# Local attention heads taken two at a time, with their 64-row score matmuls alternating between the two halves of the array

**Profile.** The page is one execution under the profiler, slowest core; times in us unless marked ns, Lnnn a source line. Parts: engine busy times, 40 slices in busy tenths (PEclk is TensorE's granted clock), DMA queues, the critical chain, the costliest instruction groups (busy, mean ns, idle before and its releaser), DMA issues. The chain is left out here.

```text
span 407.0 us, 6056 instructions; the slowest of 8 cores (404.1 to 407.3 us)
## 1 busy us (share of the span) xinstructions
PE 351.7 (86%) x1935; PEld 290.8 (71%) x1935; DVE 313.1 (77%) x765; ACT 241.7 (59%) x494; POOL 157.4 (39%) x90
## 2 busy tenths in 40 slices
PE   0358869699899999999999999999984697999896
PEld 0357757578688888788888888788863576778684
DVE  1975566744666788998999799978797779698974
ACT  3556565631778667777777868769774435254410
POOL 0073353511044414642574245746727215053300
PEclk9998999999999999999999999999999599699999
DMA  8997370200002490260234023322322770502001
GB/s 187 291 283 292 113 197 2 103 2 0 1 2 103 112 302 3 102 183 3 78 105 172 12 94 114 121 89 103 105 103 104 277 241 0 206 2 103 0 2 52
DMA packets 12127, 44.36 MB, mean 109 GB/s; under 512 B 1088, under 2 KB 4160, under 8 KB 8640
## 3 DMA queue, kind: packets, MB, share of 16 engines
q1 hardware_dynamic: 10944, 39.78, 29.7%
q10 hardware_dynamic: 1152, 4.19, 3.6%
HBM read 43.45 MB, written 0.52 MB: 108 GB/s over the span
## 5 line engine op out<-in xcount | busy, mean ns | idle before, releaser
L137 POOL TENSOR_TENSOR w_lo<-w_raw,w_hi 128x1024 fp32r<-128x1024 f32 (+1 forms) x39 | 92.2, 2374 | 84.6 <-ACT w_hi L125 84.6
L690 PE MATMUL side<-w_hi,hT_hi 128*128 128x512 f32 (+3 forms) x152 | 42.7, 406 | 7.8 <-DVE hT_lo L1002 6.6
L638 ACT ACTIVATE prob<-prob,negmax 128x256 f32<-128x256 f32 (+1 forms) x60 | 33.5, 561 | 16.7 <-DVE negmax L1099 15.9
L125 ACT ACTIVATE w_hi<-w_raw 128x1024 fp32r<-128x1024 f32 (+1 forms) x40 | 39.9, 1010 | 5.1 <-DMA w_raw<-wq 4.0
L690 PE MATMUL side<-w_lo,hT_hi 128*128 128x512 f32 (+3 forms) x152 | 39.2, 383 | 0.0
L1099 DVE CUSTOM_DVE_ANT_0 prob<-ps_s,mask_sb 128x256 f32<-128x256 f32 (+1 forms) x60 | 28.5, 487 | 13.7 <-PE ps_s L834 12.0
L690 PE MATMUL side<-w_hi,hT_lo 128*128 128x512 f32 (+3 forms) x152 | 37.7, 371 | 0.0
L458 POOL TENSOR_TENSOR k_tok<-rope_parts 128x512 f32<-128x512 f32 (+1 forms) x12 | 14.5, 1211 | 55.4 <-DVE rope_parts L924 55.4
L690 PEld LDWEIGHTS side<-w_hi,hT_hi 128*128 128x128 f32 x152 | 26.6, 204 | 12.1 <-DVE hT_lo L1002 7.0
L708 PE MATMUL side<-ident,xg 128*128 128x128 f32 x64 | 12.7, 325 | 23.8 <-ACT xg L503 15.3
L690 PEld LDWEIGHTS side<-w_lo,hT_hi 128*128 128x128 f32 x152 | 29.1, 203 | 4.9
(11 more groups left out here) (200 smaller groups left out, 963.6 us busy)
## 6 DMA issues: line engine op xcount, KB each, us to landing
xg<-x_groups SPq DMA_DIRECT2D x16, 256.0 KB, 8.8
w_raw<-wo SPq DMA_DIRECT2D x4, 1024.0 KB, 4.8
w_raw<-wq SPq DMA_DIRECT2D x3, 1024.0 KB, 9.7
w_raw<-wk SPq DMA_DIRECT2D x3, 1024.0 KB, 9.6
w_raw<-wv SPq DMA_DIRECT2D x3, 1024.0 KB, 4.8
w_late_raw<-wd SPq DMA_DIRECT2D x3, 1024.0 KB, 7.0
w_mod<-wmod SPq DMA_DIRECT2D x4, 512.0 KB, 9.4
rope_sb<-wmod ACTq DMA_DIRECT2D x4, 512.0 KB, 3.8
```

The source lines that it names most:

```text
L125: self.nc.scalar.activation(self.parts(u)[0][:, part, 0:n], raw[:, part, 0:n], ACT.Copy).then_inc(self.hi_done, 1)
L137: self.nc.gpsimd.tensor_tensor(self.parts(u)[1][:, part, 0:n], self.raw_place(u)[0][:, part, 0:n], f32(self.parts(u)[0][:, part, 0:n]), AL ...
L638: nc.scalar.activation(row, row, ACT.Exp, bias=negmax[:, c:c + 1], scale=-1.0, accum_out=den[:, c:c + 1]).then_inc(exped, 1)
L690: last = nc.tensor.matmul(out, left[a][:, c, left_cols], right[b][:, c, right_cols], start=(k == 0), stop=(k == 3 * n_chunks - 1))
```

**Timings so far.**

| | before |
|---|---|
| time, median of 3 runs | 408.47 us (408.37 to 409.85) |
| profiled execution, slowest core | 407.3 us (cores from 404.1 to 407.3 us) |
| PE busy over the span | 351.7 us, 86%, x1935 |
| DVE busy | 313.1 us, 77%, x765 |
| ACT busy | 241.7 us, 59%, x494 |
| POOL busy | 157.4 us, 39%, x90 |
| granted TensorE clock, median of each die | 0.968 and 0.970 |

**Computes.**

```python
def sliding_window_attention_blockwise(q, k, v, window_size):
    for start in range(0, L, block):
        ks, ke = max(0, start - window_size // 2), min(start + block, L)
        s = jnp.einsum('bhqd,bhkd->bhqk', q[:, :, start:ke], k[:, :, ks:ke]) * scale
        s = jnp.where(qi >= ki, s, -jnp.inf)
        a = jax.nn.softmax(s, axis=-1)
        outs.append(jnp.einsum('bhqk,bhkd->bhqd', a, v[:, :, ks:ke]))
...
ql, qg = (q[:, :LOCAL_HEADS], q[:, LOCAL_HEADS:])
out_local = sliding_window_attention_blockwise(ql, kl, vl, WINDOW)
out = jnp.concatenate([out_local, out_global], axis=1)
return jnp.einsum('blp,hp->blh', out, Wo) + bo
```

**Patch.** The loop goes over 15 pairs of heads instead of 30 heads. The scores of one query tile are computed for both heads together, their matmuls alternating between rows 0 to 63 and rows 64 to 127, each head with its own bank. The weights of both heads are turned in three groups (four blocks, four blocks, two blocks) instead of twice four and one, and the values of both heads go to one bank, which one ScalarE copy of 128x512 reads instead of two of 64x256. `prob` keeps two buffers, one for each head of the pair, so one pair's scores follow straight on the pair before; the split weights `pt_hi` and `pt_lo` have one buffer for the pair. The side units are placed two to a pair, one between the scores of the two query tiles and one after them, and the order of the K, Q, V and O units follows from it.

```diff
+GLOBAL_SIDE = {-1: [("V", 0, 2)], G_STEPS - 2: [("TK", 0)], G_STEPS - 1: [("TQ", 0)]}
...
+PAIRS = LOCAL_HEADS // 2
+
+PAIR_UNITS = [[("K", 1, 0), ("K", 1, 1)], [("K", 1, 2), ("Q", 1, 0)], [("Q", 1, 1), ("V", 1, 0)], [("V", 1, 1), ("V", 1, 2)],
+              [("K", 2, 0), ("K", 2, 1)], [("K", 2, 2), ("Q", 2, 0)], [("Q", 2, 1), ("V", 2, 0)], [("V", 2, 1), ("V", 2, 2)],
+              [("K", 3, 0), ("K", 3, 1)], [("K", 3, 2), ("Q", 3, 0)], [("Q", 3, 1), ("O", 0, 0)], [("O", 0, 1), ("V", 3, 0)],
+              [("V", 3, 1), ("V", 3, 2)], [("O", 1, 0), ("O", 1, 1)], [("O", 2, 0), ("O", 2, 1)]]
+
+
+def first_units(j):
+
+    return ([("TK", j + 1)] if j + 1 < PAIRS else []) + PAIR_UNITS[j][:1]
+
+
+def second_units(j):
+
+    return ([("TQ", j + 1)] if j + 1 < PAIRS else []) + PAIR_UNITS[j][1:] + {13: [("MR", 0)], 14: [("AG",)]}.get(j, [])
...
+SPLIT_OUTPUT = [slice(p, p + 2) for p in range(0, 12, 2)] + [slice(p, p + 1) for p in (12, 13, 14)]
...
-        pt_hi = sb("pt_hi", [P, 2, 5 * P], F32R)
-        pt_lo = sb("pt_lo", [P, 2, 5 * P], F32R)
-        aT = sb("aT", [P, 2, 4, OWN * P])
-        half = sb("half", [P, OWN * P])
-        aT_hi = sb("aT_hi", [P, 4, OWN * P], F32R)
-        aT_lo = sb("aT_lo", [P, 4, OWN * P], F32R)
+        pt_hi = sb("pt_hi", [P, 10 * P], F32R)
+        pt_lo = sb("pt_lo", [P, 10 * P], F32R)
+        both = sb("both", [P, 2, OWN * P])
+        aT = sb("aT", [P, 4, OWN * P])
+        aT_hi = sb("aT_hi", [P, 2, 4, OWN * P], F32R)
+        aT_lo = sb("aT_lo", [P, 2, 4, OWN * P], F32R)
...
+        TURNED_TO = [(0, slice(0, 4 * P)), (1, slice(4 * P, 8 * P)), (0, slice(8 * P, 10 * P))]
+
+        def turned_bank(k):
+
+            i, cols = TURNED_TO[k]
+            return ps_p[i][:, 0:cols.stop - cols.start], cols
...
+                def output_copied(pair):
+
+                    act.wait_ge(pv_done, pair + 1)
+                    if pair > 0:
+                        act.wait_ge(a_done, 2 * pair)
+                    nc.scalar.activation(both[:, :, :], ps_o[:, :].rearrange("p (h n) -> p h n", h=2), ACT.Copy).then_inc(a_copied, 1)
...
+                for j in range(PAIRS):
+                    splits = PAIR_SPLITS[j]
+                    if j > 0:
+                        weights_high(j - 1, 0)
+                        weights_high(j - 1, 1)
+                    if j > 1:
+                        output_copied(j - 2)
+                    exponents(j, 0, 0)
+                    exponents(j, 0, 1)
+                    for u in first_units(j):
                         side(u)
+                    if j > 0:
+                        weights_high(j - 1, 2)
+                    divide(j, 0)
+                    divide(j, 1)
+                    exponents(j, 1, 0)
+                    exponents(j, 1, 1)
+                    for u in second_units(j):
                         side(u)
+                    for pairs in outputs_of(j - 2):
+                        outputs_high(pairs)
+                    for name, h, u in splits:
                         w.high(act, name, (side_done, NUMBER[u] + 1), (h,))
+                    for i in (2 * j, 2 * j + 1):
+                        if i in LOAD_MODS:
+                            load_mod(LOAD_MODS[i])
...
-                def head_scores(i):
-                    _, _, pair, p0 = head(i)
-                    rows = slice(p0, p0 + D)
-                    pe.wait_ge(side_read, NUMBER["TQ", pair] + 1)
-                    for qt in range(OWN):
-                        width = (2 + qt) * P
-                        if i > 0:
-                            pe.wait_ge(row_max, 2 * (i - 1) + qt + 1)
-                        for m, (a, b) in enumerate(((q_hi, k_hi), (q_hi, k_lo), (q_lo, k_hi))):
-                            last = nc.tensor.matmul(ps_s[qt][:, 0:width], a[rows, pair % 2, qt * P:(qt + 1) * P], b[rows, pair % 2, 0:width],
+                def pair_scores(j, qt):
+
+                    width = (2 + qt) * P
+                    if qt == 0:
+                        pe.wait_ge(side_read, NUMBER["TQ", j] + 1)
+                    if j > 0 or qt == 1:
+                        pe.wait_ge(row_max, 4 * j + 2 * qt)
+                    for m, (a, b) in enumerate(((q_hi, k_hi), (q_hi, k_lo), (q_lo, k_hi))):
+                        for hd in range(2):
+                            rows = slice(hd * D, hd * D + D)
+                            last = nc.tensor.matmul(ps_s[hd][:, 0:width], a[rows, j % 2, qt * P:(qt + 1) * P], b[rows, j % 2, 0:width],
                                                     start=(m == 0), stop=(m == 2))
-                        last.then_inc(scores, 1)
-
...
+                            if m == 2:
+                                last.then_inc(scores, 1)
+
+                def turn_weights(j, k):
+
+                    if k < 2:
+                        pe.wait_ge(divided[0], 2 * j + k + 1)
+                        pe.wait_ge(divided[1], 2 * j + k + 1)
+                    if k == 2:
+                        pe.wait_ge(pt_low, 3 * j + 1)
+                    elif j > 0:
+                        pe.wait_ge(pt_low, 3 * j - k)
+                    for b, (hd, block) in enumerate([(0, 4), (1, 4)] if k == 2 else [(k, 0), (k, 2), (k, 1), (k, 3)]):
+                        last = nc.tensor.transpose(turned_bank(k)[0][:, b * P:(b + 1) * P], prob[:, hd, block * P:(block + 1) * P], ident[:, :])
                     last.then_inc(pt_turned, 1)
 
...
+                def values(j):
+
+                    o = j // 4
+                    if j % 4 == 0:
                         pe.wait_ge(side_read, NUMBER["V", o, LT - 1] + 1)
...
+                    if j == 0:
                         pe.wait_ge(g_out, G_ROWS)
                     else:
...
+                        pe.wait_ge(a_done, 2 * j)
+                    pe.wait_ge(pt_low, 3 * j + 3)
+                    for hd in range(2):
+                        out, n = hd * OWN * P, 0
+                        for t, q0, p0 in ((0, 0, 4 * hd * P), (2, P, (8 + hd) * P), (1, 0, (4 * hd + 2) * P)):
+                            for pt in (pt_hi, pt_lo):
+                                last = nc.tensor.matmul(ps_o[:, out + q0:out + OWN * P], v_tok[o % 2][:, t, 2 * (j % 4) + hd, :],
+                                                        pt[:, p0:p0 + OWN * P - q0], start=(n == 0), stop=(n == 2 * LT - 1))
+                                n += 1
                     last.then_inc(pv_done, 1)
 
...
+                        side(("O", OCTETS - 1, t), LAST_CHUNKS[part])
+
+                for j in range(PAIRS):
+                    if j > 0:
+                        turn_weights(j - 1, 0)
+                        turn_weights(j - 1, 1)
+                    pair_scores(j, 0)
+                    for u in first_units(j):
                         side(u)
...
+                    if j > 0:
+                        turn_weights(j - 1, 2)
+                    pair_scores(j, 1)
+                    for u in second_units(j):
+                        side(u)
+                    if j > 0:
+                        values(j - 1)
+                turn_weights(PAIRS - 1, 0)
+                turn_weights(PAIRS - 1, 1)
+                last_output(0)
+                turn_weights(PAIRS - 1, 2)
+                last_output(1)
+                values(PAIRS - 1)
...
+                def inverses(j, qt):
+
+                    c = slice(2 * qt, 2 * qt + 2)
+                    dve.wait_ge(exped, 4 * j + c.stop)
+                    if j > 0:
+                        dve.wait_ge(divided[qt], 2 * j)
+                    nc.vector.reciprocal(rden[:, c], den[:, c]).then_inc(rden_done, 1)
+
+                def divide(j, hd):
+
+                    dve.wait_ge(rden_done, 2 * j + 2)
+                    row = prob[:, hd, block_cols(1)]
+                    nc.vector.tensor_scalar(row, row, rden[:, 2 + hd:3 + hd], None, ALU.mult).then_inc(divided[1], 1)
+
...
+                    for hd in range(2):
+                        rows, others = slice(hd * D, hd * D + D), slice(D - hd * D, 2 * D - hd * D)
+                        nc.vector.tensor_tensor(aT[rows, pair % 4, :], ps_o[rows, hd * OWN * P:(hd + 1) * OWN * P], both[others, hd, :], ALU.add).then_inc(a_done, 1)
...
+                for j in range(PAIRS):
+                    pair_max(j, 0, 0)
+                    pair_max(j, 0, 1)
+                    if j > 0:
+                        weights_low(j - 1, 0)
+                        weights_low(j - 1, 1)
+                    inverses(j, 0)
+                    if j > 1:
+                        output(j - 2)
+                    for u in first_units(j):
                         side(u)
+                    pair_max(j, 1, 0)
+                    pair_max(j, 1, 1)
+                    if j > 0:
+                        weights_low(j - 1, 2)
+                    for i in (2 * j, 2 * j + 1):
+                        if i in HEAD_MODS:
+                            modulation(*HEAD_MODS[i])
+                        if i in FINISH_MODS:
```

(144 more changed lines are left out.)

145 lines of the change are left out of this document (28 added, 117 removed).

**Effect.** The changed kernel takes 398.94 us (median of 4 runs, 397.99 to 399.64) against 408.57 us of the kernel before in the same comparison (also 4 runs), 9.6 us less by the two medians. In the profiled execution the slowest core takes 397.4 us instead of 407.3 us, and the median of each die's cores 393.7 and 394.6 us instead of 405.8 and 406.0 us.

A forecast was written before the change was run, and what follows sets the result against it. The prediction took PE to bound the local heads, with VectorE next at 89%. From 408.5 us it took 8 us off for the stage and added 0.5 us after the last pair, giving 401 us, between 395.5 and 408.

The forecast's parts named there:

- What bounds the stage: Local heads: PE is the limit, busy 49.64 of 50 us; VectorE comes next at 89%.
- The overlap: Pair's score matmuls: two heads' matmuls on different rows and banks run beside each other, saving at most 0.90 us a pair.
- The most it could bring: Scores of the local heads: at most 0.90 us saved a pair, 13.5 us in 15 pairs.
- The part that arrives: Local heads' stage of some 170 us: about 8 of the 13.5 us arrive, the rest goes to waits.
- two reasons for the cut: Local heads: one chain per pair from scores to transposes brings waits, and VectorE at 89% has little to lose.
- The end of the local heads: After the last pair: the chain of both heads' values is a little longer, about 0.5 us.
- The sum: Whole kernel: 408.5 - 8 + 0.5 gives 401 us.
- the stage term: Local heads' stage: about 8 us shorter, 8% of PE's limit stage of some 170 us excluded waits.
- the term behind the stage: After the last pair: about 0.5 us added by the longer chain of both heads' values.
- The rival: Local heads: halves do not overlap, PE waits about 0.4 us in each pair, near 414 us; slower had chance 0.12.

**Why the prediction was right, and which terms were mis-sized.**

**What bounds the stage.** The prediction took PE for the limit of the local heads, by its busy time of 49.64 of 50 us. That was right: making PE's work shorter made the stage shorter, and PE is still busy for 50.00 of 50 us in the same stretch of the new kernel.

**The overlap.** It took the two 64-row matmuls of a pair to run side by side on the two halves of the array, which no row of before showed. They do: with both heads put on the same half and nothing else changed (the odd head then works on the even head's data), the scores of a pair take 2.14 us on PE instead of 1.27 us, the stage 167.2 us instead of 156.7 us, and the ratio of the time to that of the kernel before goes from 0.9752 to 1.0014. This is the main cause of the measured outcome: 10.5 us of the stage are the overlap of the halves. The Trainium skill says in "TensorEngine Tiling (Array Packing)", section Key Properties, that different tiles can load weights and multiply in parallel; the trace agrees, with 0.12 us from one pair of matmuls to the next where one alone took 0.12 us.

**The most it could bring.** The prediction reckoned at most 13.5 us, as 15 times the 0.90 us of one head's six matmuls. Measured on PE's timeline is 0.87 us a pair, about 13.0 us: right.

**The part that arrives.** The prediction let 8 of the 13.5 us arrive and gave the other 5.5 us to new waits. This term was mis-sized twice: the overlap alone brought 10.5 us, and the rest of the change, which the prediction put at nothing, brought 2.5 us more; together the stage became 13.0 us shorter, from 169.7 to 156.7 us. Its two reasons for the cut did not hold. The first was the chain of a pair, from scores over exponents and divisions to the transposes. It does not keep PE waiting: all of PE's waits in the stage come to 3.35 us, against 3.62 us before, with only 0.7 us of them for divided weights and 1.0 us for the keys' low parts; 1.6 us stand in front of an output projection near the end. The second was VectorE, at 89% before. It did not become the limit, since its work in the stage fell from 149.1 to 134.4 us, by far more than the merged evictions. The groups of both kernels over the local stage on core 3 show it; first before, then after (count, busy us, mean ns):

```profile
L1116 DVE TENSOR_SCALAR prob<-prob,rden 128x384 f32<-128x384 f32 x30 | 18.3, 610 | 1.1
...
L934 DVE CUSTOM_DVE_ANT_0 mask_sb<-mask_sb,silu_c 128x512 f32<-128x512 f32 x8 | 10.7, 1338 | 0.0
...
L934 DVE CUSTOM_DVE_ANT_0 rope_sb<-rope_sb,silu_c 128x512 f32<-128x512 f32 x8 | 8.2, 1021 | 1.2 <-DMA rope_sb<-wmod 1.2
```

```profile
L1140 DVE TENSOR_SCALAR prob<-prob,rden 128x384 f32<-128x384 f32 x30 | 12.4, 456 | 0.5
...
L956 DVE CUSTOM_DVE_ANT_0 rope_sb<-rope_sb,silu_c 128x512 f32<-128x512 f32 x8 | 5.8, 743 | 0.0
L956 DVE CUSTOM_DVE_ANT_0 mask_sb<-mask_sb,silu_c 128x512 f32<-128x512 f32 x8 | 5.5, 703 | 0.0
```

The same 30 divisions and 16 modulation products went from 37.2 to 23.7 us of VectorE's busy time. They read and write SBUF alone. Their length goes with what GpSimd does. Of the 30 divisions of the kernel before, the 19 that started while GpSimd was idle took 0.42 us each, and the 11 that started during one of its instructions 0.94 us on average, from 0.42 to 2.59 us; in the new kernel only 2 start during one. Of the 16 modulation products 9 started during one before and took 1.56 us on average, the others 0.68 us; now 6 do, and they take 0.79 us. That this comes with the new order of the work and not with the overlap is shown by the run with both heads on the same half, which has nearly the old pace and the short durations (452 ns a division, 742 and 699 ns a product). What the shorter work of VectorE is worth in time was not measured by itself; in the local heads it can be no more than a part of the 2.5 us.

**The end of the local heads.** The prediction added 0.5 us for the longer chain of the last pair. The direction was right and the size too small: the stretch to the feed-forward layer grew by 1.6 us on the median core. PE's wait for the last output is 4.94 us instead of 1.93 us. With the gate of the second tile moved behind the last output the wait was 2.87 us and the stretch 17.8 us, close to the 17.7 us of before; so 2.07 us of the wait are VectorE work in front of the output that runs beside GpSimd's splits of weights, a term that the prediction did not have. Of the other 0.94 us, 0.67 us are the longer chain of a pair (a copy of 0.60 instead of 0.38 us, sums of 0.88 instead of 0.43 us), close to the 0.5 us foreseen. The granted clock, at 1.00 before the wait, is at 0.50 behind it, and matmuls start 0.43 us apart there instead of 0.23 us. Part of this loss is made good before the feed-forward layer, where a later wait of PE is 1.9 us instead of 3.9 us.

**The sum.** Of the terms, -13.0 us for the stage and +1.6 us behind it make -11.4 us; the medians of the dies' cores fell by 12.1 and 11.4 us. The measured time, that of the slowest core, fell by 9.6 us. In the profiled execution the slowest core, 2, reaches its first score matmul at 139.9 us, 2.9 us later than the median core, where before the slowest was 0.6 us behind it; this spread lies ahead of the changed loop and differs from run to run (up to 141.9 us in another), and is not put down to the change. The forecast gain was 7.5 us: the stage term was 5.0 us too small, and two things took more than half of that back, the term behind the stage (1.1 us too small) and the 1.8 us between the 11.4 us of the terms and the measured 9.6 us. So that 401 us came within 2 us of the measured 398.94 us is in part luck: the mechanism was right, and the errors of its sizes stood against each other.

**The rival.** A slower time needed halves that do not overlap and a PE that waits in each pair. The timeline shows the first to be false. The second is false too: with the overlap taken away PE's waits in the stage were 1.84 us instead of 3.62 us, and the stage was still 2.5 us shorter than before.

**What to carry to other kernels.**

Where a contraction has only 64 rows and PE is the limit, put the independent matmul of another head or block on the other 64 rows and in another bank, near it in the program: here two then cost the PE time of one, and the price is buffers for both at once. Before counting on all of it, see whether the next engine, here VectorE at 89%, has room, and look at its durations beside GpSimd: its busy time fell by 13.5 us for 46 instructions in a new order. Before taking anything off for waits, ask how much PE waits already; here it was 3.6 of 170 us, and it stayed so. Look also at what stands in front of the last link of the chain at the end of a loop: two products that take 0.68 us each elsewhere lasted 5.6 us beside two splits, and moving one of them behind the link cut PE's wait by 2.07 us.

**What the runs showed of the hardware.**

- The overlap of the halves does not need alternating order. With three matmuls of one half and then three of the other, the first of the second half started with the first of the first half: the six of 256 columns took 0.55 us of PE, the same as with alternating order, and the ratio of the time to that of the kernel before was 0.9748 against 0.9752. The Trainium skill, "TensorE: Matmul & The Clock Gate", section The mechanism, says that matmuls start and end strictly in program order; here the records and the unchanged time show the matmuls of one half starting ahead of earlier ones of the other half, and the measurement decides.
- A VectorE instruction with two SBUF inputs took 2.77 and 2.83 us instead of 0.68 us while GpSimd was in two splits of about 2.7 us each (5.36 us for both). The Trainium skill, "SBUF — State Buffer", section "SBUF: two separate sides", says that such a VectorE instruction and a GpSimd instruction that reads SBUF contend for one pair of ports, which the one that starts first holds for its whole instruction. The trace agrees here: the residual, started at 290.64 us, ended at 293.41 us, about half a microsecond after the first split must have ended (an estimate: half of the two, 290.26 + 2.68 = 292.94 us), and the gate at 296.17 us, as long after the second (295.62 us). No run moved the splits, so that they are the cause is argued from these times and not shown by an experiment. It does not hold for every such pair: in the kernel before, the same gate started 0.15 us after a split and still took 0.68 us, and there the split was the longer one, 3.06 us. First VectorE, then GpSimd, kernel before:

```profile
306.46 0.68 DVE L1135 TENSOR_TENSOR yacc<-yacc,gates 128x512 f32<-128x512 f32 x1
```

```profile
306.31 3.06 POOL L137 TENSOR_TENSOR w_lo<-w_raw,w_hi 128x1024 fp32r<-128x1024 f32 x1 [3.52 <-ACT w_hi L125]
```
